# A gated cross-attention and int8-style FFN block on one core: second weight by one row block per turn, token moments straight from the aggregates

## Chip, core and metric

The program runs on one NeuronCore of a Trainium2 chip. The metric is the time of one execution on the device in microseconds (us); the kernel before was run three times. All stage times below are taken from one further execution, the profiled one.

## What is computed

The reference, cut to what matters: a layer norm feeds the keys of a time-recurrent average (wkv), and a second layer norm feeds a linear layer, a gelu and another linear layer, both quantised to 255 levels.

```python
# x, ctx (8, 512, 1024); w1 (4096, 1024); w2 (1024, 4096); all float32
x = x + tanh(g_xattn) * wkv(time_decay, time_first, k=layernorm(x), v=ctx)
def dyn_quant_linear(x, w, b):          # x per tensor, w per row
    sx = max(max|x| / 127, 1e-8);  qx = clip(round(x / sx), -127, 127)
    sw = max(max|w|(axis 1) / 127, 1e-8);  qw = clip(round(w / sw[:, None]), -127, 127)
    return (qx @ qw.T) * (sx * sw) + b
h = gelu(dyn_quant_linear(layernorm(x), w1, b1))       # exact gelu
x = x + tanh(g_ffn) * dyn_quant_linear(h, w2, b2)
```

## The kernel before, in words

The order of all work is written out by hand, engine by engine, with semaphores; each engine and SP's DMA queue runs its list strictly in order. There are four stages.

**First phase (wkv), L944 and the other `batch` functions.** Eight batches of 512 tokens, each in eight column blocks `s`. VectorE runs two scans (L875) and one combine (L880) per block; TensorE transposes keys and values in and adds the result back; ScalarE makes exponentials and reciprocals; GpSimd (POOL) multiplies `ekv` (L540) and divides (`divide`, L545). During batch b the token mean and variance of batch b+1 are made: two token tiles on VectorE by `bn_stats`/`bn_aggr` (`x_bn`, `x_moments`, L914, with a negated mean `nm` at L918 and a sum of squares `ss` at L919), two on ScalarE (`x_sums`, `x_squares`). `x_rsqrt` (ScalarE) and `x_coefs` (POOL, L518) make the scale and bias from `nm` and `ss`.

**Ramp.** The largest normalised value is found, on POOL by `partition_all_reduce` (L574); x is rounded, transposed and multiplied with the first four row blocks of w1. Two further row blocks of w1 are prepared at its end: VectorE finds their largest value (`prep_w1`, L1032), POOL rounds them in two passes (`round_weights`, L509 to L512), SP transposes them by DMA (`transpose_w1`, L336).

**Turns q = 1 to 7.** A turn is four row blocks `jj` of w1 times four token groups `tg`: 16 groups, each 16 matmuls (L1401), one gelu (L803), one maximum on VectorE (`group_max`, L1096) and one store of h to DRAM (`store_h`, L373). The result sits in four buffers `HST`, so a gelu waits until the store of four groups before has landed. Between these, SP loads and transposes the next w1 block, and w2 goes the same way, one block of 128 rows (`r`, 2 MB, buffer `W2F`) in four pieces `u`: `load_w2` (L353), `prep_w2` (L1082), `round_w2` (L582), `transpose_w2` (L343), into `W2T`. Turn 1 takes rows 0 and 1 of w2 (eight pieces), turns 2 to 6 take row q, the last turn takes row 7. The last turn also loads the first parts of h again (`load_h_part`, L399) and forms the sums of w2's quarters that the next stage needs (`w2_form`, L1112), by quarters of the inner dimension, from group n = 6 on and behind a wait for all transposes.

**Second product.** After the last gelu the largest h is found (POOL again, L614). `first_forms` (L1260) rounds the first block of 256 tokens and makes its sums; from there 16 blocks run, each seven half-size products (a Strassen-Winograd scheme: `block_product`, L1436). In the first block TensorE waits for `seed` (L826) and `copy_u2` (L837) on ScalarE, where the scaling of the next block's parts (`scale_h`, L820) stands between. POOL adds the residual and bias tile (`add_bias`, L616).

What orders the work around the change: SP's list in a turn (`turn_dma`, L378) and in the last turn (L415 on), VectorE's (`turn_dve`, L1101, and L1124 on), POOL's (`turn_pool`, L592).

## Time and profile before

| what | us |
|---|---|
| three runs: median (lowest to highest) | 1246.46 (1245.32 to 1249.62) |
| the profiled execution: its own time | 1246.42 |
| its span, first to last instruction | 1244.6 |
| first phase (wkv), to the last eviction | about 0 to 339 |
| maximum, coefficients, ramp | about 339 to 429 |
| turns 1 to 7 | about 429 to 836 |
| maximum of h, first block to its second half | about 836 to 866 |
| rest of the second product | about 866 to 1240 |

Busy shares of the span: TensorE 87%, VectorE 75%, ScalarE 51%, POOL 32%. These are averages over stages with different limits, so what a change in a stage is worth is read from that stage: which engine has no idle time there, and which wait ends last. Times of the trace count from the first instruction.

### The profile page before, as it was taken

How to read it: one execution, taken by the hardware profiler on the slowest of the kernel's cores; microseconds unless marked ns; L12 is line 12 of the kernel's file. 1: busy time of each engine (PE TensorE's matmuls, PEld its weight loads, DVE VectorE, ACT ScalarE, POOL GpSimd, SP SyncE). 2: the span in 40 equal slices, each digit the busy share in tenths (PEclk: the TensorE clock that was granted, in tenths of full speed). 3: DMA queues.
4: the chain of work that ended last, by engine and by line, in shares of the span. 5: the costliest groups of instructions: out<-in, count | busy, mean ns of one | idle time of the engine just before them, and what ended most of it. 6: DMA issues, size and time to landing. Idle time of an engine off the chain costs nothing.

```text
span 1244.6 us, 18350 instructions
## 1 busy us (share of the span) xinstructions
PE 1086.8 (87%) x5425; PEld 593.4 (48%) x5425; DVE 937.1 (75%) x1205; ACT 639.1 (51%) x952; POOL 394.6 (32%) x352
## 2 busy tenths in 40 slices
PE   2767677777569898999999999986999999999998
PEld 1656566666535443444444444432444444444443
DVE  5999999999778664546465564598878878887883
ACT  3788888886679532233333333335345445445530
POOL 2564565545400143232332333301113112211311
PEclk9988888788869998999999999998999999999999
DMA  7234445243013499999888898975677767667752
GB/s 270 94 140 174 182 156 201 107 164 135 31 64 110 142 285 267 290 280 292 280 253 273 245 280 243 319 254 194 238 276 280 245 246 291 246 240 275 277 185 102
DMA packets 183122, 268.37 MB, mean 216 GB/s; under 512 B 70272, under 2 KB 135856, under 8 KB 181040
## 3 DMA queue, kind: packets, MB, share of 16 engines
q1 hardware_dynamic: 183088, 267.97, 64.4%
q8 instruction: 15, 0.25, 0.1%
q14 instruction: 19, 0.16, 0.0%
HBM read 151.54 MB, written 100.66 MB: 203 GB/s over the span
## 4 chain that ended last, share of the span: by engine, by line
PE 57%; DVE 17%; issue 10%; ACT 4%; DMA 4%; POOL 3%; SPq 2%; DVEq 0%; POOLq 0%; ACTq 0%
PE psum L1432 26%; PE psum L1401 21%; DVE arena L875 5%; PE psum L1445 4%; PE psum L1375 4%; DVE arena L880 3%; DMA arena<-in_L_ffn_w_dram 2%; PE psum L1309 2%; DVE am L1085 1%; DVE bns L898 1%; SPq L346 1%; ACT arena L684 1%; POOL arena L545 1%; DVE hmax L1098 1%; POOL arena L510 1%
## 5 line engine op out<-in xcount | busy, mean ns | idle before, releaser
L1401 PE MATMUL psum<-arena 128*128 128x512 bf16 x1776 | 388.9, 382 | 12.8 <-ACT arena L803 8.3
L1432 PE MATMUL psum<-arena 128*128 128x512 f16 x1520 | 330.9, 379 | 3.5 <-ACT arena L840 3.5
L1401 PEld LDWEIGHTS psum<-arena 128*128 128x128 bf16 x1776 | 174.5, 98 | 226.8 <-issue 11.1
L803 ACT ACTIVATE arena<-psum,cols,sc 128x1024 f32<-128x1024 f32 x111 | 133.7, 1204 | 269.2 <-PE psum L1401 232.0
L1432 PEld LDWEIGHTS psum<-arena 128*128 128x128 f16 x1520 | 148.6, 98 | 183.1 <-ACT arena L840 4.0
L1098 DVE TENSOR_REDUCE hmax<-arena 128x1024 f32 (+1 forms) x111 | 133.5, 1217 | 106.2 <-ACT arena L803 105.8
L823 ACT ACTIVATE arena<-arena,one 128x1024 f32<-128x1024 f32 x125 | 152.4, 1237 | 81.3 <-DMA arena<-h_spill 76.6
L618 POOL TENSOR_TENSOR arena<-arena 128x1024 f32<-128x1024 f32 x32 | 85.2, 2676 | 300.6 <-DMA arena<-x_spill 292.8
L875 DVE TENSOR_TENSOR_SCAN arena<-dec,psum 128x511 f32<-128x511 f32 x128 | 148.3, 1200 | 0.0
L1309 PE MATMUL psum<-identf,arena 128*128 128x128 f32 x513 | 82.9, 314 | 71.5 <-DVE arena L880 40.7
L1178 DVE TENSOR_SCALAR arena<-arena 128x1024 f16<-128x1024 f32 x128 | 108.0, 848 | 42.5 <-ACT arena L823 42.4
L545 POOL TENSOR_TENSOR arena<-arena 128x512 f32<-128x512 f32 x64 | 81.3, 1270 | 130.7 <-ACT arena L692 125.6
L510 POOL TENSOR_SCALAR arena<-arena,iw 128x1024 f32<-128x1024 f32 x32 | 35.8, 1118 | 245.1 <-DVE sc L1038 164.8
L1336 PE MATMUL psum<-arena 128*128 128x128 f32 x512 | 77.2, 297 | 39.1 <-POOL arena L545 38.9
L1309 PEld LDWEIGHTS psum<-identf,arena 128*128 128x128 f32 x513 | 67.8, 161 | 78.8 <-DVE arena L880 49.7
L1336 PEld LDWEIGHTS psum<-arena 128*128 128x128 f32 x512 | 69.5, 206 | 51.4 <-POOL arena L545 49.4
L880 DVE SCALAR_TENSOR_TENSOR arena<-psum,eu,arena 128x1024 f32<-128x1024 f32 x64 | 82.2, 1284 | 2.9
L1332 PE MATMUL psum<-arena,identf 128*128 (+1 forms) x256 | 82.3, 480 | 0.0
L691 ACT ACTIVATE arena<-arena,lsc 128x512 f32<-128x512 f32 x64 | 46.3, 723 | 68.8 <-DVE arena L880 68.3
L540 POOL TENSOR_TENSOR arena<-arena 128x512 f32<-128x512 f32 x62 | 78.2, 1283 | 1.4 <-ACT arena L666 1.4
L1445 PE MATMUL psum<-arena 128*128 128x512 f16 x272 | 63.6, 388 | 10.7 <-DVE arena L1178 7.3
L512 POOL TENSOR_SCALAR arena<-arena 128x1024 f16<-128x1024 f32 (+1 forms) x64 | 66.9, 1045 | 12.8 <-POOL arena L510 12.8
(130 smaller groups left out, 1142.7 us busy)
## 6 DMA issues: line engine op xcount, KB each, us to landing
arena<-h_spill SPq DMA_DIRECT2D x128, 512.0 KB, 4.7
h_spill<-arena SPq DMA_DIRECT2D x112, 512.0 KB, 4.2
arena<-in_ctx_dram SPq DMA_DIRECT2D x16, 1024.0 KB, 11.8
x_spill<-arena SPq DMA_DIRECT2D x8, 2048.0 KB, 6.6
arena<-in_L_ffn_w_dram SPq DMA_DIRECT2D x32, 512.0 KB, 4.8
arena<-in_L_ffn_w_dram SPq DMA_DIRECT2D x8, 2048.0 KB, 9.8
arena<-x_spill SPq DMA_DIRECT2D x32, 512.0 KB, 5.4
out_dram<-arena SPq DMA_DIRECT2D x32, 512.0 KB, 2.7
```

The lines of the kernel that those rows point to most:

```text
L545: nc.gpsimd.tensor_tensor(nd[:, 0, :], nd[:, 0, :], nd[:, 1, :], ALU.mult).then_inc(y_ready, 1)
L803: nc.scalar.activation(HST[slot].rearrange("p (a s) -> p a s", a=2), psum[:, 2 * (slot % 2):2 * (slot % 2) + 2, :], ACT.Gelu, scale=sc1[:, ...
L823: nc.scalar.activation(h_part(B, q8), h_part(B, q8), ACT.Identity, scale=ish, bias=magic_c).then_inc(hn_ready, 1)
L875: nc.vector.tensor_tensor_scan(out=STATE[:, a, 1:T], data0=dec[:, s:s + 1].to_broadcast([P, T - 1]), data1=kv[:, a, 0:T - 1], initial=0.0, ...
L880: nc.vector.scalar_tensor_tensor(out=ND[s % 2], in0=kv, scalar=eu[:, s:s + 1], in1=STATE[:, :, 0:T], op0=ALU.mult, op1=ALU.add).then_inc(n ...
L1098: nc.vector.tensor_reduce(hmax[:, bass.ds(RAMP_GELU + g, 1)], HST[slot], axis=AX, op=ALU.max, apply_absolute_value=True).then_inc(h_max, 1)
L1178: nc.vector.tensor_scalar(dst.rearrange("p t i s -> p i t s"), h_part(B, q8).rearrange("p i (t s) -> p i t s", t=2), -MAGIC, None, ALU.add ...
L1309: last = nc.tensor.transpose(dst(i), src(i), ident)
L1336: last = nc.tensor.matmul(y_at(t, p)[:, at:at + P], ND[s % 2][:, 0, t * P:(t + 1) * P], TGI, start=False, stop=True, skip_group_check=True)
L1401: last = nc.tensor.matmul(bank(2 * (slot % 2) + h), W1S[jj][:, c, :], xqT(2 * tg_ + h)[:, c, :], start=(c == 0), stop=(c == NC - 1))
L1432: last = nc.tensor.matmul(bank(k), lhs[:, i, :], rhs[:, i, :], start=(i == 0 and not onto), stop=(i == KH - 1), skip_group_check=onto)
L1445: last = nc.tensor.matmul(bank(0), lhs[:, i, :], rhs[:, i, :], start=(i == 0 and not onto), stop=(i == KH - 1), skip_group_check=onto)
```

## The change

1. **Moments.** `x_moments` ends at `bn_aggr`, which now writes into a table `bnm` for both parities; L918 and L919 are gone. ScalarE's two tiles leave a scaled mean `m32` and a variance, and POOL gets one small instruction that turns `m32` into a mean. `x_coefs` takes mean and variance from `bnm`.
2. **POOL behind the first all-reduce.** A one-column `tensor_scalar` into `pool_word` follows it.
3. **w2 by rows.** Turn q takes row q-1 (one piece per `jj`, its transpose one `jj` later); `prep_w2` stands behind the third group's maximum (`tg == 2`) and no more behind the first. Row 7 is loaded in turn 1 into a buffer of its own, `W2G` (space of the ramp and of `SROW`), and its largest value is found in turn 1. The last turn rounds and transposes rows 7 and 6, nine pieces with the one left over. The reloads of h move from n = 1 and 7 to n = 5, 9 and 10.
4. **Sums of w2 by column blocks**, in an order that needs row 6 last; the wait for all transposes moves from n = 6 to n = 10, and the first product waits for all 16 sums.
5. **First block.** `seed(0)` stands ahead of `scale_h(1, (0, 1))`, and POOL's bias adds begin behind `first_forms` (`hs_ready` 8).

```diff
@@ VectorE, x_moments
                     own(last_bn)
-                    bn_join(tiles)
-                    c = slice(NT * par, NT * par + len(tiles))
-                    own(nc.vector.tensor_scalar(nm[:, c], bnm[:, 0:len(tiles), 0], -1.0, None, ALU.mult))
-                    nc.vector.tensor_scalar(ss[:, c], bnm[:, 0:len(tiles), 1], float(D), None, ALU.mult
-                                            ).then_inc(bn_ready, 1)
+                    dve.sem_inc(dve_steps, 1)
+                    for t in tiles:
+                        last_bn = nc.vector.bn_aggr(bnm[:, NT * par + t, :], bns[:, t, :])
+                    last_bn.then_inc(bn_ready, 1)
@@ POOL, x_coefs and behind the first all-reduce
+                    if not isinstance(b, int) or b > 0:
+                        by_act = slice(NT * par + ACT_TILES[0], NT * par + NT)
+                        nc.gpsimd.tensor_scalar(bnm[:, by_act, 0], m32[:, by_act], ROOT, 0.0, ALU.mult, ALU.add)
...
                 nc.gpsimd.partition_all_reduce(ams, amr, P, RMAX).then_inc(amr_ready, 1)
+                nc.gpsimd.tensor_scalar(pool_word, magic_c, 1.0, 0.0, ALU.mult, ALU.add)
@@ SP, turn_dma
-                        if first and tg in (1, 2):
-                            u = 2 * jj + tg - 1
-                            transpose_w2(u, u // 4, u % 4)
-                        if not first and tg == 1:
-                            transpose_w2(G0 * q + jj, q, jj)
-                        if first and tg == 2 and jj == 1:
-                            load_w2(1)
+                        if tg == 1 and jj:
+                            transpose_w2(G0 * (q - 1) + jj - 1, q - 1, jj - 1)
+                        if tg == 1 and jj == 0 and not first:
+                            transpose_w2(G0 * (q - 1) - 1, q - 2, G0 - 1)
+                        if first and tg == 3 and jj == 1:
+                            for k in range(4):
+                                sp.dma_start(W2G[k], w2[ROW_G * P:, k * D:(k + 1) * D]).then_inc(w2g_ld, 16)
                         if tg == 2 and jj == 3:
-                            load_w2(q + 1)
+                            load_w2(q)
@@ VectorE, turn_dve
-                        if tg_ == 0 and isinstance(q, int) and jj % 2 == 0:
-                            prep_w2(jj // 2)
-                        if tg_ == 0 and not isinstance(q, int) and jj == 0:
-                            prep_w2(q)
+                        if tg_ == 2 and jj == 0:
+                            prep_w2(q - 1)
+                        if tg_ == 2 and jj == 3 and isinstance(q, int):
+                            prep_w2g()
@@ VectorE, w2_form and the last turn
-                    c = slice(4 * c, 4 * c + 4)
-                    nc.vector.tensor_tensor(dst[:, c, :], a[:, c, :], b[:, c, :], ALU.subtract).then_inc(w2f_ready, 1)
+                    c_ = slice(c * P, (c + 1) * P)
+                    nc.vector.tensor_tensor(dst[:, :, c_], a[:, :, c_], b[:, :, c_], ALU.subtract).then_inc(w2f_ready, 1)
...
+                    for t, c in {6: ((1, 0), (1, 1)), 7: ((1, 3), (3, 0)), 8: ((3, 1), (3, 3)), 9: ((2, 0), (2, 1)),
+                                 10: ((2, 3), (1, 2)), 11: ((3, 2), (2, 2)), 12: ((4, 0), (4, 1)), 13: ((4, 3),),
+                                 14: ((4, 2),)}.get(n, ()):
+                        w2_form(t, c)
@@ ScalarE, block_act; POOL ahead of add_bias
+                    first = isinstance(B, int) and B == 0
+                    if first:
+                        seed(B)
                     if more:
                         scale_h(B + 1, (0, 1))
-                    seed(B)
+                    if not first:
+                        seed(B)
...
+                pool.wait_ge(hs_ready, 8)
```

Three places show how the lists stand. SP's queue in turn 1, second and third row block `jj`, before (L375 stores h, L351 loads w1, L341 transposes w1, L346 transposes w2, L355 loads a row of w2):

```order
L341 DMA_TRANSPOSE arena<-arena 128x8x128
L375 DMA h_spill<-arena 128x4x256
L351 DMA arena<-in_L_ffn_w_dram 128x1024
L346 DMA_TRANSPOSE arena<-arena 128x8x128
L375 DMA h_spill<-arena 128x4x256
L346 DMA_TRANSPOSE arena<-arena 128x8x128
L355 DMA arena<-in_L_ffn_w_dram 128x2x2048
L375 DMA h_spill<-arena 128x4x256 x2
L341 DMA_TRANSPOSE arena<-arena 128x8x128
```

The same stretch of SP's queue in the change (L383 stores h, L359 loads w1, L348 and L354 transpose w1 and w2, L403 loads row 7):

```order
L348 DMA_TRANSPOSE arena<-arena 128x8x128
L383 DMA h_spill<-arena 128x4x256
L359 DMA arena<-in_L_ffn_w_dram 128x1024
L354 DMA_TRANSPOSE arena<-arena 128x8x128
L383 DMA h_spill<-arena 128x4x256 x2
L403 DMA arena<-in_L_ffn_w_dram 128x1024 x4
L383 DMA h_spill<-arena 128x4x256
L348 DMA_TRANSPOSE arena<-arena 128x8x128
```

One transpose of w2 per row block is left of two, and the 2 MB load stands one store later, as four pieces.

POOL from the first all-reduce to the first rounding of the turns, before (an `ISA` row is an instruction of the queue itself, here the one that sets POOL's library):

```order
L574 ISA
L574 ISA one<-one 128x1
L510 ISA
L510 TENSOR_SCALAR arena<-arena,iw 128x1024
L512 TENSOR_SCALAR arena<-arena 128x1024
```

and in the change (L590 is the all-reduce, L591 the new instruction, L523 and L525 the rounding):

```order
L590 ISA
L590 ISA one<-one 128x1
L591 ISA
L591 TENSOR_SCALAR one<-one 128x1
L523 TENSOR_SCALAR arena<-arena,iw 128x1024
L525 TENSOR_SCALAR arena<-arena 128x1024
```

The library instruction, which stood between the waits of the first rounding and the rounding itself, now stands directly behind the all-reduce.

SP's queue in the last turn from the row 7 pieces on, in the change (L410 loads parts of h):

```order
L354 DMA_TRANSPOSE arena<-arena 128x8x128
L410 DMA arena<-h_spill 128x1024 x3
L383 DMA h_spill<-arena 128x4x256
L354 DMA_TRANSPOSE arena<-arena 128x8x128
L383 DMA h_spill<-arena 128x4x256
L354 DMA_TRANSPOSE arena<-arena 128x8x128
L383 DMA h_spill<-arena 128x4x256
L354 DMA_TRANSPOSE arena<-arena 128x8x128
L383 DMA h_spill<-arena 128x4x256
L354 DMA_TRANSPOSE arena<-arena 128x8x128
L410 DMA arena<-h_spill 128x1024 x4
```

Every store of h up to n = 9 now has a transpose of w2 behind it, where four had one before.

## Rows read from the trace of the kernel before

**Rows 1.** Busy time by stretch, one batch: us, PE, PEld, DVE, ACT, POOL, PEclk, DMA, GB/s

```profile
176.60:215.40 38.80, 26.90 (x154) 23.05 (x153) 37.85 (x47) 32.26 (x75) 21.39 (x24) 0.87 0.43 163
```

**Rows 2.** Timeline of all engines, same batch (start us, us, engine, line)

```profile
185.94 0.28 DVE L903 BATCH_NORM_AGGREGATE bnm<-bns 128x2 f32<-128x12 f32 x2 [0.16 <-DVE bns L898]
...
186.18 1.27 POOL L545 TENSOR_TENSOR arena<-arena 128x512 f32<-128x512 f32 x1 [1.07 <-ACT arena L692]
186.25 1.22 DVE L918 TENSOR_SCALAR nm<-bnm 128x2 f32<-128x2 f32 x1
...
187.67 0.16 DVE L873 COPY arena<-psum 128x2 f32<-128x2 f32 x1
```

**Rows 3.** Line L918, all eight: duration in ns, shortest/median/longest

```profile
L918 DVE TENSOR_SCALAR nm<-bnm x8: 170/1213/1228, 12.4 to 263.9; 128x2 f32<-128x2 f32 x7, 128x4 f32<-128x4 f32 x1
```

**Rows 4.** Timeline, end of the ramp and first group of turn 1

```profile
421.70 7.08 PE L1375 MATMUL psum<-arena 128*128 128x512 bf16 x32 [0.40 <-DVE arena L1024]
...
427.49 1.10 POOL L510 TENSOR_SCALAR arena<-arena,iw 128x1024 f32<-128x1024 f32 x1 [80.33 <-issue]
...
429.95 1.36 SPq L341 DMA_TRANSPOSE arena<-arena  x1
...
433.25 8.12 PE L1401 MATMUL psum<-arena 128*128 128x512 bf16 x29 [4.47 <-DMA arena<-arena]
```

**Rows 5.** Line L510, POOL's queue instruction ahead of it (ns, first and last start)

```profile
L510 POOLq MODIFY_POOL_CONFIG  x2: 11/11/11, 420.7 to 420.7; - x2
```

**Rows 6.** Busy time by stretch, turns 1 and 3 (columns as in rows 1)

```profile
433.20:438.90 5.70, 5.65 (x19) 2.28 (x20) 0.61 (x1) 0.00 (x0) 0.00 (x0) 0.70 1.08 314
...
463.00:486.00 23.00, 17.44 (x80) 7.72 (x80) 8.03 (x8) 6.07 (x6) 5.63 (x6) 0.98 1.06 282
486.00:500.00 14.00, 13.82 (x51) 5.72 (x52) 10.52 (x13) 3.91 (x5) 10.05 (x10) 0.78 0.84 240
...
530.00:585.00 55.00, 55.00 (x257) 24.91 (x256) 31.80 (x36) 19.26 (x16) 18.27 (x17) 1.00 0.94 283
```

**Rows 7.** Timeline, the longest stall of turn 1

```profile
476.41 7.20 SPq L341 DMA_TRANSPOSE arena<-arena  x1
...
484.92 1.21 ACT L803 ACTIVATE arena<-psum,cols,sc 128x1024 f32<-128x1024 f32 x1 [9.53 <-DMA h_spill<-arena]
...
486.18 14.09 PE L1401 MATMUL psum<-arena 128*128 128x512 bf16 x51 [5.51 <-ACT arena L803]
```

**Rows 8.** The page's costliest groups: out<-in, count, busy, mean ns, idle before, releaser

```profile
L1401 PE MATMUL psum<-arena 128*128 128x512 bf16 x1776 | 388.9, 382 | 12.8 <-ACT arena L803 8.3
...
L1098 DVE TENSOR_REDUCE hmax<-arena 128x1024 f32 (+1 forms) x111 | 133.5, 1217 | 106.2 <-ACT arena L803 105.8
...
L1085 DVE TENSOR_REDUCE am<-arena 128x4096 f32 (+1 forms) x8 | 35.3, 4419 | 33.2 <-DMA arena<-in_L_ffn_w_dram 33.2
```

**Rows 9.** Timeline, last turn: sums of w2, last matmuls, last gelu, last maxima

```profile
810.98 2.36 DVE L1115 TENSOR_TENSOR arena<-arena 128x2048 f16<-128x2048 f16 x2 [5.68 <-DMA arena<-arena]
...
831.94 3.62 PE L1425 MATMUL psum<-arena 128*128 128x512 bf16 x16
...
835.71 0.78 ACT L795 ACTIVATE arena<-psum,cols,sc 128x512 f32<-128x512 f32 x1 [0.95 <-PE psum L1425]
...
838.15 1.27 DVE L1131 TENSOR_REDUCE hmax<-arena 128x1 f32<-128x512 f32 x2
```

**Rows 10.** Line L1273, a sum of two halves of h: duration in ns

```profile
L1273 DVE TENSOR_TENSOR arena<-arena x2: 679/1698/2718, 850.6 to 853.3; 128x1024 f16<-128x1024 f16 x2
```

**Rows 11.** Timeline, the first block of the second product

```profile
847.69 5.13 POOL L618 TENSOR_TENSOR arena<-arena 128x1024 f32<-128x1024 f32 x2 [7.41 <-issue]
...
851.95 3.63 PE L1445 MATMUL psum<-arena 128*128 128x512 f16 x16 [3.43 <-ACT psum L830]
...
858.41 2.50 DVE L1178 TENSOR_SCALAR arena<-arena 128x1024 f16<-128x1024 f32 x4
...
865.97 10.53 PE L1432 MATMUL psum<-arena 128*128 128x512 f16 x48 [3.48 <-ACT arena L840]
```

More of the change, by code:

```diff
@@ L1 @@
+import math
 import concourse.bass as bass
@@ L150, in flamingo_wkv_ffn @@
         U2, E5 = words(X[6], 512), words(X[6] + 512, 512)
+        W2G = [words(a, 1024) for a in (E_W, E_W + 1024, E_W + 2048, X[6] + 2048)]
         HF0 = [words(a, 1024).rearrange("p (i s) -> p i s", i=4)
@@ L188, in flamingo_wkv_ffn @@
         amr, ams, y0, y1, y2c, isx, sx = (one[:, i:i + 1] for i in range(6, 13))
-        hmr, hms, sh, ish, tsh, iw2 = (one[:, i:i + 1] for i in range(13, 19))
+        hmr, hms, sh, ish, tsh, iw2, iw2g, pool_word = (one[:, i:i + 1] for i in range(13, 21))
+        am2g = one[:, 24:28]
         psum = es.enter_context(nc.psum_tensor("psum", [P, 8, 512], F32))
@@ L421, in _ @@
                             sp.wait_ge(s, H_ST_LAST)
+                    if n == 0:
+                        transpose_w2(23, 5, 3)
+                    if n in (2, 3, 4, 5):
+                        transpose_w2(22 + n, ROW_G, n - 2)
+                    if n in (6, 7, 8, 9):
+                        transpose_w2(22 + n, 6, n - 6)
+                    if n == 5:
+                        sp.wait_ge(w2_b, 28)
                         for q8 in range(3):
                             load_h_part(0, q8)
-                    if 3 <= n < 7:
-                        transpose_w2(25 + n, 7, n - 3)
-                    if n == 7:
+                    if n == 9:
+                        for s in h_st[0:2]:
+                            sp.wait_ge(s, H_ST_LAST + 2 * 16)
+                        for q8 in range(4, 8):
+                            load_h_part(0, q8)
+                    if n == 10:
                         for s in w2_tr:
@@ L429, in _ @@
                         load_h_part(0, 3)
-                        sp.wait_ge(w2_b, 4 * NC)
-                        for q8 in range(4, 7):
-                            load_h_part(0, q8)
-                        for s in h_st[0:2]:
-                            sp.wait_ge(s, H_ST_LAST + 2 * 16)
-                        load_h_part(0, 7)
                 sp.wait_ge(x2_st, 16 * 7)
@@ L610, in _ @@
                 for k in range(4):
-                    round_w2(28 + k, 7, k % 2, k, 14 + k // 2)
+                    round_w2(24 + k, 2, iw2g, W2G[k], k % 2, 12 + k // 2)
+                for k in range(4):
+                    round_w2(28 + k, NC, iw2, w2_piece(k), k % 2, 14 + k // 2)
                 pool.wait_ge(hm_ready, 1)
                 nc.gpsimd.partition_all_reduce(hms, hmr, P, RMAX).then_inc(hmr_ready, 1)
+                pool.wait_ge(hs_ready, 8)
                 def add_bias(B, tt):
@@ L648, in x_squares @@
                         apart()
-                        stat.count(nc.scalar.activation(qb[:, k, :], x_at(b)[:, t, :], ACT.Square, bias=nm[:, c:c + 1],
-                                                        accum_out=ss[:, c:c + 1]))
+                        stat.count(nc.scalar.activation(qb[:, k, :], x_at(b)[:, t, :], ACT.Square, scale=-1.0 / ROOT,
+                                                        bias=m32[:, c:c + 1], accum_out=bnm[:, c, 1:2]))
                 def x_rsqrt(b, par):
@@ L656, in x_rsqrt @@
                     act.wait_ge(bn_ready, b + 1)
-                    own(nc.scalar.activation(lv[:, c], ss[:, c], ACT.Ln, scale=1.0 / D, bias=eps_c))
+                    own(nc.scalar.activation(lv[:, c], bnm[:, c, 1], ACT.Ln, bias=eps_c))
                     nc.scalar.activation(rstd[:, c], lv[:, c], ACT.Exp, scale=-0.5).then_inc(x_r0, 1)
@@ L898, in bn_half @@
                     return nc.vector.bn_stats(bns[:, t, 6 * a:6 * a + 6], x_at(b)[:, t, a * HALF:(a + 1) * HALF])
-                def bn_join(tiles):
-                    dve.sem_inc(dve_steps, 1)
-                    for t in tiles:
-                        last_bn = nc.vector.bn_aggr(bnm[:, t, :], bns[:, t, :])
-                    own(last_bn)
                 def x_bn(b, gen, par, t):
@@ L1099, in group_max, with prep_w2g @@
                                             apply_absolute_value=True).then_inc(h_max, 1)
+                def prep_w2g():
+                    dve.wait_ge(w2g_ld, 64)
+                    c = am2[:, ROW_G:ROW_G + 1]
+                    for k in range(4):
+                        last = nc.vector.tensor_reduce(am2g[:, k:k + 1], W2G[k], axis=AX, op=ALU.max,
+                                                       apply_absolute_value=True)
+                    own(last)
+                    dve.sem_inc(dve_steps, 1)
+                    own(nc.vector.tensor_reduce(c, am2g, axis=AX, op=ALU.max))
+                    w_scales(c, sw2[:, ROW_G:ROW_G + 1], iw2g).then_inc(w2_inv, 1)
                 def turn_dve(q, jj):
```

85 lines of the change are left out of this document (35 added, 50 removed).

## The prediction, as it stood before the run

> **What bounds the kernel now.** The kernel is four stages with four limits, so I read the busy time by stretch first, then the timeline of each stretch that is not clean, then the single lines whose price a term needs.
>
> In the first phase VectorE is the limit: in one batch of 38.80 us it works 37.85, ScalarE 32.26, TensorE 26.90, POOL 21.39 [rows 1]. What leaves VectorE's list there comes off the batch, as long as ScalarE, with 6.5 us of room, can follow.
>
> In the turns TensorE is the limit, and where it runs undisturbed it is full: 55.00 of 55 us at a granted clock of 1.00 [rows 6]. All its idle time in the turns is 12.8 us [rows 8], and it lies in the first turn and the start of the second: 4.47 us ahead of the first group, where TensorE waits for the first transposed block [rows 4], and 8.3 us later, of which 5.51 stand in one stall. That stall is a chain of waits: SP holds its queue 7.20 us on a transpose, so a store of h goes out late, ScalarE waits 9.53 us for its buffer, TensorE 5.51 us for ScalarE [rows 7]. After a stall the granted clock is lower for some microseconds: 0.70 in the first 5.7 us of the turns, 0.78 over the 14 us behind the long stall [rows 6], that is, part of the stretch at the lower level of 1.2 GHz.
>
> Between turns and second product VectorE ends last: the last gelu is done at 836.49, but the last two maxima run only from 838.15, because sums of w2 stand ahead of them, which themselves had waited 5.68 us for transposes [rows 9]. In the first block TensorE then waits twice for ScalarE, 3.43 and 3.48 us [rows 11].
>
> **The change part by part.**
>
> *Moments.* L918 is two numbers per partition, yet it takes 1.21 us in seven batches and 0.17 in the first one [rows 3]. In the timeline it begins 0.07 us after a POOL product and ends with it [rows 2]: it waits for POOL, not for its own work. From the end of the aggregate (185.94 + 0.28 = 186.22) to the next scan step at 187.67 pass 1.45 us, all of which goes. Bounds: 0.24 us a batch if the 1.21 us only move to another instruction, 1.5 if the next step also starts under the aggregate's tail. What follows is a copy from PSUM, a scan and a combine, and POOL works beside their like all through the batch with VectorE at 97% busy, so I take 1.45: 7 x 1.45 = 10.2, and at the start of the program two instructions of 0.17, about 0.3. Sum 10.5 us. POOL's added small instruction is hidden under its 17 us of idle time a batch.
>
> *POOL behind the all-reduce.* The first rounding has its inputs at 420.7, when POOL's queue sets its library, and starts at 427.49: 6.8 us in which nothing is awaited [rows 4, 5]. The same shows after the second all-reduce, 7.41 us ahead of the first bias add [rows 11]. With the small instruction this time falls at about 347, where POOL idles. The rounding then ends at about 423.1, the transpose is issued there and lands 3.3 us later (429.95 to 433.25), at 426.4. The ramp ends at 428.78, so TensorE goes on without a gap: 4.47 us. It also keeps its clock: the first group took 5.65 us and a group at full clock takes 3.45 (32 matmuls in 7.08, less 0.2 of drain, is 0.216 each), 2.2 us. Sum 6.7. Bounds: nothing if the library is set again, 6.7 at most. Everything SP, VectorE and POOL do for turn 1 also starts some 7 us earlier, so TensorE, 6.7 us earlier, does not run into it.
>
> *Rows of w2.* In turn 1 SP loses five transposes and as many waits for POOL; the load stays at three times 2 MB. What remains is the list of turns 2 to 6, in which TensorE had no idle time. So the other 12.8 - 4.47 = 8.3 us and the clock behind the long stall, 14 x 0.22 = 3.1, can go: 11.4. Two things may keep some of it. The DMA engines were busy 1.06 in the stretch of the stall [rows 6], and turn 1 still moves 2 MB more than a steady turn (0.94). And the maximum of a row of w2, 4.42 us, now stands behind the third group's: with four group maxima of 1.22 and a w1 block's, which reads as much as one of those, it makes 10.5 of the 13.8 us of a row block [rows 8], the store of h behind it may be some microseconds late, and four buffers of 3.45 us cover that. I keep 2 us of stall: 9.4 gained, bounds 0 and 11.4.
>
> *End of the turns.* The sums start without the wait of 5.68 us, and the last of 16 comes one group earlier, so the maxima can follow the last gelu. Then they start at 836.5 less half a microsecond of queue, and not at 838.15: up to 2.2 us. Against this, POOL now rounds the last pieces beside the first sums. No row shows a sum beside a rounding; the nearest, a sum beside a bias add, took 2718 ns instead of 679 [rows 10], the length of the add. A rounding pass is 1.10 us [rows 4]; four or five such waits, of which VectorE's later room (groups 13 and 14 have one sum) gives most back, leave 1.0. I take 1.5, bounds -1 and 2.2.
> The Trainium skill speaks against the change here ("SBUF — State Buffer", section "Who interferes with whom"): a VectorE instruction with two SBUF inputs and a POOL instruction that reads SBUF shut each other out, the first to start holding the port to its end. By it this term is the 1.0, by the undisturbed pairs of sums of 2.36 us [rows 9] it is the 2.2; that it holds for roundings as for adds, no run here shows.
>
> *First block.* Without POOL's adds (847.69 to 852.82 [rows 11]) the sums of h lose 2718 - 679 = 2.0 us and the roundings of parts ahead of them about 2, so VectorE comes to the next block's first part 4 us earlier than 858.41. Its buffers come free, their reload is issued, and ScalarE scales them ahead of the copy that TensorE awaits until 865.97: that moves by 4 us too. The early `seed` takes the 3.43 us wait, which without this would only lengthen the second one. The bias adds then start late (behind the sums, plus the 7.4 us of library), at some 861 in old time, and meet VectorE's roundings of block 1, which have 10 us until TensorE needs them. 4.0 us, bounds 2 and 4.5.
>
> Sum against the profiled execution's own 1246.42 (0.04 under the median of the runs): 10.5 + 6.7 + 9.4 + 1.5 + 4.0 = 32.1, so **1214 us**.
>
> **Rivals.**
> 1. *The stall stays.* The DMA engines are full in turn 1 (1.06), the loads are the same, and a transpose behind 2 MB still holds SP. Against it: five of its transposes are gone, and steady turns run at 0.94 without a gap. The 9.4 us fall out: 1223.6.
> 2. *The wait on POOL moves* to another of VectorE's instructions, say the small `tensor_scalar` of `x2_mean` 4 us later. For it: the waiting one is always short and has no work of its own to blame. Against it: that instruction lies between POOL's products. 7 x 1.21 = 8.5 us come back: 1222.7.
> 3. *The small instruction does not take the library load*, and the change so far doesn't do what it says; the idle 4.47 us and the low clock stay: 1221.
> 4. *The last turn stalls; slower.* Nine transposes of w2 now stand between the stores of h, each waits for a rounding and each rounding for the transpose two before it. If each held SP as the one of 7.20 us [rows 7], a group would take SP 7.8 us, not 3.45; over nine groups 39 us, less the 10 that four buffers cover, 29 idle, and a low clock after each restart at up to 3 us, 24 more: 1267. It decides from the point at which a transpose holds SP over 3 us on average. Against it: turns 2 to 6 held eight a turn without idle time.
>
> **How the numbers follow.** The forecast has 0.70, the stall that stays 0.15, the wait that moves 0.06, the library 0.05, the last turn 0.04. The forecast's own range is 1209 (all upper bounds: 10.8 + 6.7 + 11.4 + 2.2 + 4.5 = 35.6, and a little) to 1219. The range takes in rivals 1 to 3 with the last two terms at their low ends (1224 + 4.5): **1207 to 1229**. A measurement here can tell about 0.3%, 3.7 us. Only rival 4 reaches that band: faster 0.96, same 0.01, slower 0.03.
>
> **What would show it.** Batches of 37.3 instead of 38.8 us and nothing of 1.2 us behind the aggregates; the first rounding of the turns right behind its scale and no idle time of TensorE between ramp and turns; no stall in turns 1 and 2; maxima that follow the last gelu at once; one wait of TensorE in the first block, some 2.5 us. Wrong would be: batches that keep their length, a gelu that waits over 5 us for a store in turn 1, idle time of TensorE in the last turn.

## The result, and the profile after

| | before | changed |
|---|---|---|
| median of four runs (lowest to highest), us | 1247.36 (1245.32 to 1249.62) | 1212.59 (1210.94 to 1214.56) |
| ratio, 95% interval | | 0.9721 (0.9698 to 0.9745) |
| the profiled execution: its own time, us | 1246.42 | 1213.08 |
| its span, us | 1244.6 | 1211.0 |

The forecast was 1214, in 1207 to 1229. The two traces show how the lead of 33.6 us in the span builds up: by how much earlier the changed kernel reaches each point.

| point | before | changed | lead | gained since |
|---|---|---|---|---|
| last token mean of the first phase (L887, now L913) | 339.09 | 329.02 | 10.1 | 10.1 |
| first matmul of the turns (L1401, L1423) | 433.25 | 418.29 | 15.0 | 4.9 |
| last matmul of the turns (L1425, L1447) | 831.94 | 803.40 | 28.5 | 13.6 |
| coefficient of h used on ScalarE (L823, L845) | 840.70 | 811.91 | 28.8 | 0.3 |
| second wait in the first block is over (L1432, L1454) | 865.97 | 833.32 | 32.7 | 3.9 |
| end of the span | 1244.6 | 1211.0 | 33.6 | 0.9 |

Two batches of the first phase in the changed kernel by stretch (columns as in [rows 1]):

```profile
139.00:176.20 37.20, 26.32 (x162) 22.74 (x161) 36.30 (x45) 32.17 (x75) 21.56 (x24) 0.91 0.45 169
176.20:213.50 37.30, 28.27 (x166) 25.08 (x165) 36.41 (x45) 32.27 (x76) 21.55 (x24) 0.84 0.44 169
```

A batch is 1.5 us shorter than in [rows 1], and VectorE's busy time is shorter by the same 1.5. The place of [rows 2] in the changed kernel's timeline:

```profile
180.90 0.28 DVE L938 BATCH_NORM_AGGREGATE bnm<-bns 128x2 f32<-128x12 f32 x2 [0.16 <-DVE bns L924]
...
181.10 0.16 DVE L899 COPY arena<-psum 128x2 f32<-128x2 f32 x1
181.14 1.26 POOL L561 TENSOR_TENSOR arena<-arena 128x512 f32<-128x512 f32 x1 [1.07 <-ACT arena L713]
181.17 1.21 DVE L901 TENSOR_TENSOR_SCAN arena<-dec,psum 128x511 f32<-128x511 f32 x1
```

POOL's product runs as before, and VectorE's copy and scan run beside it at their own lengths. The 1.2 us did not move to another instruction.

The timeline around both places of [rows 4] (the all-reduce with the small instruction, then the ramp's end):

```profile
336.71 0.38 POOL L590 PARTITION_ALL_REDUCE one<-one  x1 [9.24 <-DVE one L1019]
343.93 0.65 POOL L591 TENSOR_SCALAR one<-one 128x1 f32<-128x1 f32 x1 [6.84 <-issue]
...
409.91 0.21 DVE L1057 TENSOR_SCALAR sc<-sw,one 128x1 f32<-128x1 f32 x1
...
410.33 1.11 POOL L523 TENSOR_SCALAR arena<-arena,iw 128x1024 f32<-128x1024 f32 x1 [65.75 <-DVE sc L1057]
411.38 7.08 PE L1397 MATMUL psum<-arena 128*128 128x512 bf16 x32 [0.40 <-DVE arena L1043]
...
418.29 1.89 PE L1423 MATMUL psum<-arena 128*128 128x512 bf16 x8
```

The 6.84 us "issue" now stand ahead of the small instruction at 337, the rounding follows its scale, and TensorE goes from ramp to turns without a gap. The turns by stretch and in the page's groups (columns as in [rows 6] and [rows 8]):

```profile
418.40:423.40 5.00, 5.00 (x25) 2.25 (x23) 2.44 (x5) 1.89 (x2) 0.08 (x1) 1.00 1.05 325
...
450.00:480.00 30.00, 30.00 (x140) 13.58 (x139) 18.08 (x24) 10.73 (x9) 8.61 (x8) 1.00 1.03 294
480.00:510.00 30.00, 30.00 (x140) 13.62 (x139) 20.58 (x25) 10.84 (x9) 10.04 (x10) 1.00 1.01 338
```

```profile
L1423 PE MATMUL psum<-arena 128*128 128x512 bf16 x1776 | 383.6, 379 | 0.0
```

No idle time is left in the turns (12.8 us in [rows 8]) and the clock is 1.00 from the first group on (0.70 and 0.78 in [rows 6]). The DMA engines are as full as before (1.03, 1.05); full engines alone made no stall.

The end of the last turn and the first block, the places of [rows 9] and [rows 11]:

```profile
777.07 2.86 POOL L523 TENSOR_SCALAR arena<-arena,one 128x1024 f32<-128x1024 f32 x1 [0.40 <-DMA arena<-arena]
...
785.25 1.12 POOL L523 TENSOR_SCALAR arena<-arena,one 128x1024 f32<-128x1024 f32 x1 [4.08 <-issue]
785.36 4.05 DVE L1152 TENSOR_TENSOR arena<-arena 128x2048 f16<-128x2048 f16 x2
786.56 1.78 POOL L525 TENSOR_SCALAR arena<-arena 128x1024 f16<-128x1024 f32 x1 [0.20 <-POOL arena L523]
788.32 2.08 POOL L523 TENSOR_SCALAR arena<-arena,one 128x1024 f32<-128x1024 f32 x1
...
790.46 3.18 DVE L1152 TENSOR_TENSOR arena<-arena 128x2048 f16<-128x2048 f16 x2
...
795.76 2.36 DVE L1152 TENSOR_TENSOR arena<-arena 128x2048 f16<-128x2048 f16 x2 [0.99 <-issue]
...
803.40 3.62 PE L1447 MATMUL psum<-arena 128*128 128x512 bf16 x16
...
806.69 1.45 ACT L816 ACTIVATE arena<-psum,cols,sc 128x512 f32<-128x512 f32 x2 [1.42 <-DMA h_spill<-arena]
...
808.23 1.22 DVE L1152 TENSOR_TENSOR arena<-arena 128x2048 f16<-128x2048 f16 x1
...
809.36 1.27 DVE L1168 TENSOR_REDUCE hmax<-arena 128x1 f32<-128x512 f32 x2
...
811.91 5.77 ACT L845 ACTIVATE arena<-arena,one 128x1024 f32<-128x1024 f32 x5 [3.77 <-DVE one L1189]
...
820.95 3.63 PE L1467 MATMUL psum<-arena 128*128 128x512 f16 x16 [0.67 <-ACT psum L852]
...
833.32 1.04 PE L1454 MATMUL psum<-arena 128*128 128x512 f16 x4 [1.84 <-ACT arena L862]
```

A pair of sums of w2, 2.36 us undisturbed, took 4.05 beside the roundings. The rounding pass that began 0.11 us ahead of the pair kept its 1.12; the two behind it took 1.78 and 2.08 for their 1.04 and 1.12. The last gelu ended at 808.14, but a sum still stood ahead of the last maxima, so they began 1.2 us later. In the first block TensorE's waits of 3.43 and 3.48 us became 0.67 and 1.84.

### The profile page after: what moved, and what is told of

It reads as the page before. It is cut to its first block, busy times and chain, and to the rows that moved or that the text cites. A ratio compares the mean times of both kernels' runs of the same rounds, so it can differ in the third digit from the quotient of the medians.

```text
span 1211.0 us, 18316 instructions
## 1 busy us (share of the span) xinstructions
PE 1077.0 (89%) x5425; PEld 588.8 (49%) x5425; DVE 933.9 (77%) x1193; ACT 639.1 (53%) x952; POOL 399.0 (33%) x360
## 4 chain that ended last, share of the span: by engine, by line
PE 68%; DVE 14%; issue 9%; ACT 5%; POOL 2%; DMA 1%; DVEq 0%; ACTq 0%; SPq 0%; POOLq 0%
PE psum L1423 30%; PE psum L1454 27%; DVE arena L901 5%; PE psum L1397 4%; PE psum L1467 4%; DVE arena L906 3%; PE psum L1331 2%; DVE bns L924 1%; ACT arena L705 1%; ACT arena L712 1%; PE psum L1354 1%; ACT arena L696 1%; DVE mx L960 1%; ACT arena L687 1%; POOL arena L561 1%
## 5 line engine op out<-in xcount | busy, mean ns | idle before, releaser
L1423 PE MATMUL psum<-arena 128*128 128x512 bf16 x1776 | 383.6, 379 | 0.0
L1454 PE MATMUL psum<-arena 128*128 128x512 f16 x1520 | 330.9, 379 | 1.8 <-ACT arena L862 1.8
L1423 PEld LDWEIGHTS psum<-arena 128*128 128x128 bf16 x1776 | 173.8, 98 | 209.3
L1454 PEld LDWEIGHTS psum<-arena 128*128 128x128 f16 x1520 | 148.7, 98 | 181.4 <-ACT arena L862 2.3
L845 ACT ACTIVATE arena<-arena,one 128x1024 f32<-128x1024 f32 x125 | 152.4, 1238 | 78.8 <-DMA arena<-h_spill 74.6
L1200 DVE TENSOR_SCALAR arena<-arena 128x1024 f16<-128x1024 f32 x128 | 113.0, 888 | 42.2 <-ACT arena L845 42.1
L523 POOL TENSOR_SCALAR arena<-arena,iw 128x1024 f32<-128x1024 f32 x32 | 35.8, 1118 | 228.8 <-DVE sc L1057 228.8
L1354 PE MATMUL psum<-arena,identf 128*128 (+1 forms) x256 | 78.0, 459 | 0.0
L525 POOL TENSOR_SCALAR arena<-arena 128x1024 f16<-128x1024 f32 (+1 forms) x64 | 68.5, 1071 | 12.5 <-POOL arena L523 12.5
```

Of the source, the lines that this page charges most:

```text
L845: nc.scalar.activation(h_part(B, q8), h_part(B, q8), ACT.Identity, scale=ish, bias=magic_c).then_inc(hn_ready, 1)
L1200: nc.vector.tensor_scalar(dst.rearrange("p t i s -> p i t s"), h_part(B, q8).rearrange("p i (t s) -> p i t s", t=2), -MAGIC, None, ALU.add ...
L1423: last = nc.tensor.matmul(bank(2 * (slot % 2) + h), W1S[jj][:, c, :], xqT(2 * tg_ + h)[:, c, :], start=(c == 0), stop=(c == NC - 1))
L1454: last = nc.tensor.matmul(bank(k), lhs[:, i, :], rhs[:, i, :], start=(i == 0 and not onto), stop=(i == KH - 1), skip_group_check=onto)
```

## The experiments

Each kernel ran five times, and has its ratio to the kernel before on the same chip. A difference to the change is the difference of the two ratios times 1247.4 us; the change's own interval makes it uncertain by about 3 us, so terms of that size are read from the traces.

**1. Which small instruction waits for POOL.** e2 and e3 add one VectorE instruction to the change, at L918's old place, into a tile that nobody reads:

```diff
-                    last_bn.then_inc(bn_ready, 1)
+                    own(last_bn)
+                    c = slice(NT * par, NT * par + len(tiles))
+                    nc.vector.tensor_scalar(probe[:, 0:len(tiles)], bnm[:, c, 0], -1.0, None, ALU.mult)        # e2
+                    nc.vector.tensor_reduce(probe[:, 0:len(tiles)], bnm[:, c, :], axis=AX, op=ALU.max)         # e3
```

> The changed kernel with a tensor_scalar on VectorE behind the aggregates, where L918 stood: it negates the two means into a tile that nobody reads. Theory (this instruction waits for POOL's product under way, whatever it is for): it takes 1.21 us in seven batches, with 0.1 us for its semaphore and start; 7 x 1.45 + 0.2 = 10.3 us slower than the change, 1222.9. Rival (the 1.21 us were a pairing of the old program that the new batch does not have): 0.17 us each, with its start 7 x 0.4 = 2.8 us slower, 1215.4.

> The changed kernel with a tensor_reduce of the same two pairs of numbers at the same place, into the same unread tile. Theory (it is the kind of instruction that waits for POOL, since copies from PSUM, scans and aggregates beside the same product do not): about 0.2 us each and no wait, 7 x 0.45 = 3 us slower than the change, 1215.7. Rival (any small VectorE instruction with an SBUF input waits for POOL's product there): the 10 us of the tensor_scalar, 1222.9.

e2 took 1222.01 us (ratio 0.9790, 0.9776 to 0.9803), 8.6 more than the change; e3 1213.82 (0.9719, 0.9706 to 0.9732), the same. The added line in e2 and in e3 (ns: shortest, median, longest):

```profile
L942 DVE TENSOR_SCALAR one<-bnm x8: 170/1215/1216, 12.9 to 264.6; 128x2 f32<-128x2 f32 x7, 128x4 f32<-128x4 f32 x1
```

```profile
L942 DVE TENSOR_REDUCE one<-bnm x8: 157/157/161, 12.1 to 255.9; 128x2 f32<-128x4 f32 x7, 128x4 f32<-128x8 f32 x1
```

The last token mean of the first phase came at 339.2 in e2 and 329.4 in e3 (329.0 in the change, 339.1 before). So the whole of the first term is that one instruction, 10.2 us by the traces, and its price depends on what kind it is: as a reduction of the same numbers it would cost 0.4 us in all.
The Trainium skill ("SBUF — State Buffer", section "Who interferes with whom") names `tensor_scalar` among the VectorE instructions that can take the ports which VectorE and POOL share, and says of `tensor_reduce` on this chip that it never contends; 1215 against 157 ns agrees.

**2. The small instruction behind the all-reduce**, taken out of the change (e1), and added alone to the kernel before (e4):

```diff
-                nc.gpsimd.tensor_scalar(pool_word, magic_c, 1.0, 0.0, ALU.mult, ALU.add)
```

> The changed kernel without POOL's small instruction behind the first all-reduce. Theory (the small instruction takes the setting of the library, 6.84 us, off the first rounding): the first rounding starts some 6.8 us after its scale, TensorE idles about 4.5 us between ramp and turns and runs at a lower clock behind it; 6.7 us slower than the change, 1219.3. Rival (the library is set early enough anyway, or the turns absorb the late start): within 1 us of the change, 1212.6.

> The kernel before with nothing but POOL's small instruction added behind its first all-reduce. Theory (idle 4.47 us and low clock go, and the stall of turn 1 stays, since its transposes and loads are the same): 6.7 us faster than before, 1240.7, with the transpose that holds SP 7.20 us and the 5.5 us of TensorE's wait still there. Rival A (the stall came from the late start of turn 1): up to 18 us faster, 1229. Rival B (the turns give the gain back): same time as before, the idle time of TensorE in turn 1 grows by 4 to 7 us.

e1 took 1221.18 us (0.9779, 0.9765 to 0.9792), 7.2 more than the change. Its first rounding and first matmuls of the turns:

```profile
416.80 1.11 POOL L523 TENSOR_SCALAR arena<-arena,iw 128x1024 f32<-128x1024 f32 x1 [81.05 <-issue]
...
422.56 7.79 PE L1422 MATMUL psum<-arena 128*128 128x512 bf16 x25 [4.71 <-DMA arena<-arena]
```

4.71 us of idle time, and then the granted clock was 0.60 over the next 5.7 us: from first to last matmul start its turns took 387.33 us, those of the change 385.11. 4.71 + 2.22 = 6.9. e4 took 1240.69 us (0.9947, 0.9933 to 0.9961), 6.6 less than before, and kept the stall:

```profile
469.19 6.87 SPq L341 DMA_TRANSPOSE arena<-arena  x1
...
477.18 1.21 ACT L804 ACTIVATE arena<-psum,cols,sc 128x1024 f32<-128x1024 f32 x1 [9.00 <-DMA h_spill<-arena]
478.44 11.76 PE L1402 MATMUL psum<-arena 128*128 128x512 bf16 x47 [4.90 <-ACT arena L804]
```

The page gives 8.5 us of TensorE's idle time for all of e4's turns, against the 8.3 of the prediction: the terms of POOL and of w2 are separate.

**3. What of the new list took the stall away.** e5 puts five transposes back on SP in turn 1, e6 puts `prep_w2` back behind the first group, e7 loads row 7 one group earlier:

```diff
+                        if first and tg == 2:                               # e5; once more at tg == 1, jj == 0
+                            sp.dma_start_transpose(W2T[:, 8 * jj:8 * jj + 8, 7 * P:8 * P], arena[:, 0:512].bitcast(F16)
+                                                   ).then_inc(w2_more, 16)
...
-                        if tg_ == 2 and jj == 0:
+                        if tg_ == 0 and jj == 0:                            # e6
...
-                        if first and tg == 3 and jj == 1:
+                        if first and tg == 2 and jj == 1:                   # e7
```

> The changed kernel with five more transposes of one piece's size on SP in turn 1 (one behind the second group's of the first row block, one behind each third group's store), into a region that the last turn overwrites; no rounding and no wait belongs to them. Theory (SP's transposes are what made turn 1 stall): a store of h goes out over 10 us late again, TensorE waits 4 to 6 us and its clock falls behind it; 4 to 9 us slower than the change, 1217 to 1222. Rival (it was the place of the load or of row 0's maximum): TensorE without idle time, within 1 us of the change.

> The changed kernel with the maximum of w2's row behind the first group's maximum of its turn again, as before, and no more behind the third's. Theory (that place made gelus wait some 4 us for the maxima, but four buffers cover it, and the stall came from SP): TensorE without idle time, within 1 us of the change, 1212.6. Rival (the place of the 4.4 us maximum made the stall): 4 us of TensorE's idle time or more in turn 1, 4 to 9 us slower, 1217 to 1222.

> The changed kernel with the load of row 7 one group earlier in turn 1, ahead of the store of the second row block's last group, where before loaded its second row. Theory (the number of transposes decides, not the load's place): the store behind the load goes out some 4 us later, which the four buffers cover; within 1 us of the change, 1212.6. Rival (the place of the 2 MB decides): a transpose that holds SP some 7 us with two stores behind it, TensorE idle 4 us or more, 1217 to 1222.

e5 took 1217.93 us (0.9770, 0.9757 to 0.9784), 6.1 more than the change. Its profiled execution, the fastest of the five, shows the chain of [rows 7] again, in a smaller size (between the two rows the gelu waited 6.81 us for a store of h):

```profile
485.87 6.39 SPq L349 DMA_TRANSPOSE arena<-arena  x1
...
494.19 283.35 PE L1431 MATMUL psum<-arena 128*128 128x512 bf16 x1286 [2.57 <-ACT arena L832]
```

The granted clock stayed 1.00 behind this wait, so the trace has 2.6 us of the 11.4 that this part of the change gained, and the runs say about 6, to be known within 3. The transposes bring back part of the stall; the old list also had a wait for POOL with each, and what made up the rest was not tried.

e6 (1213.59 us, 0.9726, 0.9713 to 0.9739) and e7 (1213.94, 0.9734, 0.9721 to 0.9747) made TensorE wait 0.19 us in the turns and not at all (the pages of e5 to e7 count 1.8 us of idle time more, with 35 of 1776 matmul records missing and nothing that TensorE waited for): neither the place of the maximum nor that of the load, each alone, had made the stall. In e6, though, gelus waited 15.7 us for stores between 418 and 500, 8.0 in the change: that place takes some of the spare room. Whether the five transposes weigh by the time that they hold SP or by what they move was not tried apart.

**4. The sums of w2 and the roundings.** e8 rounds one column of 1024 in the last eight pieces of w2, so that POOL is hardly busy beside the sums (the other columns keep older values):

```diff
-                    round_weights(W2B[slot], piece, inv, w2_b)
+                    round_weights(W2B[slot][:, 0:cols], piece[:, 0:cols], inv, w2_b)        # cols = 1 in the last eight
```

> The changed kernel, with the last eight pieces of w2 (rows 7 and 6) rounded in one column of 1024 only; the other columns keep older values. Theory (the sums of w2 are late since POOL's roundings and they shut each other out, 1.7 and 0.8 us in two pairs and 0.6 in the scaling of a bias row): all pairs of sums take 2.36 us, the last sum ends before the last gelu, and the last maxima start 1.2 us earlier, right behind it; 1.2 us faster than the change. Rival (VectorE is late by its own work or by the wait for transposes, which 16 sums one group earlier bring): the last maxima still stand 1.2 us behind the last gelu, same time.

It took 1210.61 us (0.9706, 0.9691 to 0.9722), 1.9 less than the change, which the runs cannot tell from none; the trace can. Every pair of sums took 2.36 us, and the last maxima came right behind the gelus:

```profile
807.33 1.38 DVE L1168 TENSOR_REDUCE hmax<-arena 128x1 f32<-128x512 f32 x2
```

From the end of the last matmul (start plus 3.62) to the coefficient passed 2.9 us (807.07 to 809.98), 4.9 in the change, 5.1 before: the roundings cost 2.0 us there. The profiled change was a good case. Nine profiled executions (the change's, e1 to e3, e5 to e7, e9, e10) have this place as the change has it: in two VectorE waited 1.0 us for the last transposes and TensorE 7.0 us for the first block, in seven 4.3 to 5.9 and 8.7 to 9.6. Before, TensorE's wait was 7.26, so in those seven this part of the change lost 1.4 us or more. The traces show where the two cases part, at the third pair of sums. In the two good ones a rounding began 0.11 and 0.24 us ahead of that pair, as in the rows above. In six of the others the pair began 0.13 to 0.64 us ahead, and the rounding took 2.6 to 3.1 us; e1 has it so:

```profile
791.86 2.35 DVE L1151 TENSOR_TENSOR arena<-arena 128x2048 f16<-128x2048 f16 x2
792.33 2.79 POOL L523 TENSOR_SCALAR arena<-arena,one 128x1024 f32<-128x1024 f32 x1 [4.05 <-issue]
...
803.92 2.36 DVE L1151 TENSOR_TENSOR arena<-arena 128x2048 f16<-128x2048 f16 x2 [4.29 <-issue]
```

(In e7 the same happens one pair later.) The last roundings, and the transposes behind them, then come later. That this order alone makes the difference was not tried.

**5. The first block**: e9 without POOL's wait for the sums, e10 with the seed back behind the scaling:

```diff
-                pool.wait_ge(hs_ready, 8)                # e9
...
-                    if first:                            # e10: seed(B) behind scale_h(B + 1, (0, 1)) for every B
-                        seed(B)
```

> The changed kernel without POOL's wait for the first block's sums ahead of the bias adds. Theory (the adds beside VectorE's sums and roundings cost about 2 us of sums and as much of roundings ahead of the next block's first part): POOL's two adds start 7.4 us behind the all-reduce, two sums of h take up to 2.7 us, VectorE comes 2 to 4 us later to the next block's first part, TensorE's second wait in the first block grows from 1.84 us by as much; 3 us slower than the change. Rival (the adds meet VectorE's roundings in either place): within 1 us.

> The changed kernel with the seed of the first block behind the scaling of the next block's first two parts again. Theory (it is only the first of two waits of TensorE; what ends last is the copy of the second): TensorE waits some 3.1 us ahead of the second half of the first product, and less in its second wait of 1.84 us: 0 to 1.3 us slower than the change. Rival (the whole wait comes on top): 2.5 us slower.

e9 took 1219.54 us (0.9768, 0.9754 to 0.9783), 5.9 more than the change, e10 1217.20 (0.9752, 0.9738 to 0.9766), 3.9 more. VectorE beside POOL's adds in e9, then TensorE in e9 and in e10:

```profile
819.05 5.25 DVE L1198 TENSOR_SCALAR arena<-arena 128x1024 f16<-128x1024 f32 x5 [0.18 <-ACT arena L843]
...
821.02 5.50 POOL L637 TENSOR_TENSOR arena<-arena 128x1024 f32<-128x1024 f32 x2 [7.06 <-issue]
...
824.34 3.34 DVE L1293 TENSOR_TENSOR arena<-arena 128x1024 f16<-128x1024 f16 x2
...
832.12 2.50 DVE L1198 TENSOR_SCALAR arena<-arena 128x1024 f16<-128x1024 f32 x4
```

```profile
822.93 3.63 PE L1465 MATMUL psum<-arena 128*128 128x512 f16 x16 [0.68 <-ACT psum L850]
827.74 7.08 PE L1452 MATMUL psum<-arena 128*128 128x512 f16 x32 [1.18 <-DVE arena L1293]
839.62 13.06 PE L1452 MATMUL psum<-arena 128*128 128x512 f16 x48 [4.80 <-ACT arena L860]
```

```profile
824.45 5.31 PE L1464 MATMUL psum<-arena 128*128 128x512 f16 x16 [4.04 <-ACT psum L852]
...
837.36 10.53 PE L1451 MATMUL psum<-arena 128*128 128x512 f16 x48 [0.69 <-ACT arena L862]
```

Since the end of the last turn varies, the block is measured from the coefficient to the end of the second wait: 25.3 us before, 21.4 in the change, 25.2 in e9 (814.38 to 839.62), 24.4 in e10 (812.94 to 837.36); in seven other profiled executions with the change's first block (e1 to e3, e5 to e8) it is 20.8 to 21.1. So the early seed alone brings nothing, the late adds alone 0.9, both together 3.9: each of two chains covers the other. VectorE's chain is as predicted: from the coefficient to its roundings of the next block's first part (the row of four) pass 17.7 us before and in e9, and 13.5 in the change (811.91 to 825.44):

```profile
816.58 3.10 DVE L1200 TENSOR_SCALAR arena<-arena 128x1024 f16<-128x1024 f32 x5 [0.17 <-ACT arena L845]
...
825.44 2.50 DVE L1200 TENSOR_SCALAR arena<-arena 128x1024 f16<-128x1024 f32 x4
```

Two further losses of e9's profiled execution lie outside the block: its coefficient came 6.9 us behind the last matmul and not 4.9, and behind its wait of 4.80 us the granted clock was 0.52 for 5.4 us, so that 48 matmuls took 13.06 us for 10.53. For e10 I had expected 0 to 1.3 us, and it lost 3.0 in the block: the first wait grew by 3.37 and the second gave back 1.15; behind the longer wait the granted clock was 0.68, where it is 1.00 in the change, and 16 matmuls took 5.31 us for 3.63; the ones ahead of it took 0.91 less. 3.37 - 1.15 + 1.68 - 0.91 = 3.0.

**6. A version that does more.** e11 relieves the last turn by experiment 4's reading and the first block:

```diff
-                    if n == 9:                           # reload of h's parts 4 to 7
+                    if n == 11:
...
-                    if n == 10:                          # reload of part 3
+                    if n == 12:
...
-                    if n in (6, 7, 10):                  # VectorE's waits for transposes
+                    if n in (6, 7, 11):
...
-                                 10: ((2, 3), (1, 2)), 11: ((3, 2), (2, 2)), 12: ((4, 0), (4, 1)), 13: ((4, 3),),
-                                 14: ((4, 2),)}.get(n, ()):
+                                 10: ((2, 3),), 11: ((1, 2), (3, 2)), 12: ((2, 2), (4, 0)), 13: ((4, 1),),
+                                 14: ((4, 3),)}.get(n, ()):      # w2_form(4, 2) moves into block_dve, first block
...
-                        scale_h(B + 1, (4, 5))
+                        scale_h(B + 1, (4,) if first else (4, 5))        # then copy_u2, then the rest
```

> The changed kernel with its last turn relieved: the reload of h's parts 4 to 7 moves from n = 9 to 11 and that of part 3 from n = 10 to 12, behind the stores that the last gelus wait for; VectorE's wait for all transposes from n = 10 to 11, and one sum of w2, (4, 2), into the first block; and in the first block the copy of U2 ahead of the scaling of the next block's sixth part. Theory (the last maxima are late since VectorE lags and the last gelu waits for stores of h): the last maxima follow the last gelu, the coefficient of h is ready 2.9 us behind the last matmul's end and not 4.9, and the copy comes 1.1 us earlier: 3 us faster than the change, 1209.5. Rival (what leaves there is lost to the reloaded parts, which now come late for the first products): within 1 us of the change or slower.

1212.15 us (0.9711, 0.9697 to 0.9725): 1.2 less than the change, not to be told from none. The gelus wait for no store, the coefficient comes 4.15 us behind the last matmul, but the profiled execution, the slowest of the five at 1216.41, has a new wait of 3.09 us in the second block, for the copy of U2, which there still stands behind a reloaded part. e12 goes on from it: the transposes of w2 in the last turn begin at n = 1, a group that had none in the change, U2 is copied earlier in every block, and the sum (4, 2) moves behind the next rounding of the first block:

```diff
-                    if n in (2, 3, 4, 5):
-                        transpose_w2(22 + n, ROW_G, n - 2)
-                    if n in (6, 7, 8, 9):
-                        transpose_w2(22 + n, 6, n - 6)
+                    if n in (1, 2, 3, 4):
+                        transpose_w2(23 + n, ROW_G, n - 1)
+                    if n in (5, 6, 7, 8):
+                        transpose_w2(23 + n, 6, n - 5)
...
-                        scale_h(B + 1, (4,) if first else (4, 5))
+                        scale_h(B + 1, (4,))             # then copy_u2, then the rest
```

> The version before this one, with three more edits: SP transposes the eight pieces of rows 7 and 6 one group earlier (n = 1 to 8); U2 is copied ahead of the scaling of the sixth part in every block; and the sum (4, 2) stands behind the next rounding of the first block. Theory (what was left there was VectorE's 2.6 us wait for the last transposes, a wait of 3.1 us for the copy in the second block, and 0.5 us behind a sum that met POOL's adds): VectorE does not wait for transposes in the last turn, the coefficient of h is ready about 3 us behind the last matmul's end and not 4.1, and TensorE waits only 1.6 us in the first two blocks: 3 us faster than the change, 1209.5, and 1 to 2 faster than the version before. Rival (the last turn's transposes take their place one group earlier from something else): a store of h goes out late in groups 1 to 8, TensorE idles in the last turn, same time as the change or slower.

1210.03 us (0.9701, 0.9688 to 0.9714), five runs from 1208.96 to 1210.33, all below the change's lowest, 1210.94. The end of its last turn and its first block:

```profile
803.01 3.62 PE L1449 MATMUL psum<-arena 128*128 128x512 bf16 x16
811.66 5.56 PE L1469 MATMUL psum<-arena 128*128 128x512 f16 x16 [5.03 <-DVE arena L1200]
...
829.29 7.08 PE L1456 MATMUL psum<-arena 128*128 128x512 f16 x32 [0.87 <-ACT arena L862]
836.90 3.61 PE L1456 MATMUL psum<-arena 128*128 128x512 f16 x16 [0.53 <-DVE arena L1152]
```

VectorE no longer waits for transposes in the last turn, and the coefficient comes 2.9 us behind the last matmul (806.63 to 809.54). TensorE waits 5.03 us between turns and second product where the change waits 7.00, and 0.87 + 0.53 where it waits 1.84. By the ratios it is 2.5 us faster than the change, which is not shown beyond the noise: the two intervals overlap, and the runs, which do not, were not taken side by side.

## Why the prediction was right, point by point

- **Moments, 10.5 us: 10.1.** The instruction waited for POOL's product (e2 against e3), and nothing else took over its wait: rival 2's candidate, the small `tensor_scalar` of `x2_mean`, has a median of 170 ns (171 before). Rival 2 fell.
- **POOL behind the all-reduce, 6.7 us: 6.9** (e1: 4.71 idle, 2.22 clock; e4 alone 6.6). Rival 3 fell.
- **Rows of w2, 9.4 us: 11.4** (13.6 in the turns less the 2.2 of the clock). The step "I keep 2 us of stall" was one too many: gelus did wait for stores, up to 3.3 us, but four buffers covered all of it. Rival 1 fell; e5 shows that it was near, since five transposes more bring a part of stall and loss back.
- **End of the turns, 1.5 us: 0.3.** The mechanism was right, its size not. The term that was off is the price of the overlap, "four or five such waits ... leave 1.0" of loss: e8 measures 2.0, nearly all of the 2.2 to be won. (Besides, 2.2 less 1.0 is 1.2; for the other 0.3 of the 1.5 the prediction gives no reason.) I took it that groups 13 and 14 give most of the lag back; they did not, for VectorE also waits behind the late roundings for the last transposes, 1.0 us in the profiled execution and 4.3 to 5.9 in others. The 0.3 is the good case: in seven of the nine executions the coefficient came 6.6 to 7.5 us behind the last matmul, where it was 5.1 before, so that the term is a loss there. That a rounding and a sum hold each other up as an add and a sum do, which no run showed then, these rows show. Of the signs named, "maxima that follow the last gelu at once" did not come.
- **First block, 4.0 us: 3.9.** VectorE came 4.2 us earlier to the next block's first part, as the sum has it (4). Its path is worth that only together with the early seed (e9, e10), as "which without this would only lengthen the second one" said of the seed; that the same holds the other way round I had not worked out.
- **Not in the sum: 0.9 us** at the very end. From the second wait of the first block to its last matmul TensorE is busy without a gap for 373.13 us in both traces. The gain lies behind VectorE's last instruction, where the last output is stored: 4.0 us to the end of the span before and in e4, 3.1 in the change and in every version of it. The cause was not tried.

Measured terms: 10.1 + 6.9 + 11.4 + 0.3 + 3.9 + 0.9 = 33.5. Two misses of 2.0 and 1.2 us with opposite signs, and the last 0.9, leave the total 1.4 above 32.1. So that the time came within 2 us of the forecast is in part luck: the misses cancel, and these terms are read from an execution with the better end of the last turn. Rival 4 fell: with nine transposes of w2 in the last turn TensorE had no idle time there.

## What to carry to other kernels

Look for short instructions that last as long as one of the other engine: they wait for it, and another kind of instruction (here a reduction), or none, takes the wait away. Where two chains end in the same wait, undoing or doing one of them alone tells little; only both together paid in the first block. And when work is put beside another engine's to start earlier, take the price of each overlap from a row of that very pair, or bound it by the longer of the two: here the guess was half of what it cost.

## What the runs showed of the hardware

- Two elements per partition cost 1215 ns as a `tensor_scalar` and 157 ns as a `tensor_reduce` beside the same POOL product (e2, e3).
- A tensor_tensor sum of two SBUF inputs and a POOL rounding lengthen each other: pairs of sums 4.05 and 3.18 us for 2.36, roundings up to 2.86 for 1.12 in the change. In these rows the one that starts first keeps its length and the other pays: a rounding 0.11 us ahead of a pair took 1.12 and the pair 4.05; a pair 0.47 us ahead took 2.35 and the rounding 2.79 (e1). In e8 a POOL rounding of one column, 0.26 us alone, once took 2.19 beside a pair of sums.
- After an all-reduce POOL's next ordinary instruction, where it had nothing else to wait for, starts 6.7 to 7.5 us late over the runs: a rounding (6.8, before), an add (7.41, before; 7.06, e9), a one-column instruction (6.84 ahead of L591; 6.71 in e4, 7.54 in e8).
The Trainium skill ("GPSIMD Engine Reference", section "2.1 Instruction dispatch") gives about 6 us for the first call to a freshly loaded kernel of POOL, measured from the queue instruction that also stands ahead of the late rounding in [rows 5]. The rows here are about one more; that they are such calls is read from that instruction alone.
